# Decoder stack on one core: cross-attention output bias moved from GpSimd to TensorE, and a scaling step moved one place in VectorE's order

## The chip, the cores and the metric

The kernel runs on one core of one Trainium2 chip. The metric is the device time of one execution in microseconds (us), the median of three runs. The engines are named as in the profile: PE is TensorE (PEld its weight loads, PEq its sequencer), DVE is VectorE, ACT is ScalarE, POOL is GpSimd, SP the sync engine, which here only issues transfers.

## The reference

A pre-norm decoder of four layers on `x` of 16 x 112 x 256 (batches, tokens, channels) with a context of 16 x 375 x 256, all float32. It is computed as fourteen stages one behind the other. The change is in the second, the cross-attention of layer 0, whose share of the reference comes to this (16 heads of 64, `l2norm` over each head's 64 values):

```python
n = layernorm(x)                       # 16 x 112 x 256
h = layernorm(n) * ln1_g + ln1_b
c = layernorm(ctx_1024) * ln1_g + ln1_b
q, k, v = split(h @ wq), split(c @ wk), split(c @ wv)
q, k = l2norm(q), l2norm(k)
o = (q @ (k.T @ v))                    # linear attention, no softmax
y = n + merge(o) @ wo + bo             # then an MLP, the next stage
```

Here the kernel multiplies in another order: it makes g = cT k per batch (256 x 1024), and from it and `wv` the 64 x 64 matrix k.T v of each head.

## The kernel before

The stage is class `L0Cross` (L711 to L1031). Each engine has its own program, in the order in which it is written out by hand; they meet only at semaphores, which `Progress` counts (`step` raises one, `at` gives the value to wait for). The stage loops over eight chunks (C) of two batches (W = 2). For each chunk TensorE does, in this order:

1. `turn_context(0)`: transposes of the normed context of batch 0 (L947); transposes of `h` (L210); then, once the addition to `y` of the last chunk is done, `turn_context(1)`.
2. "wide": N = 8 products of 1024 columns (L971), i = 0 and 1 the queries of the two batches, i = 2 to 7 three blocks of keys for each. Each takes two of PSUM's eight banks, and number i takes the banks of number i - 4, so from i = 4 on it waits for `unit` i - 4.
3. For each batch u the transposes of its unit-length queries (L978), which wait for `unit` N - 4 + u, that is 4 for u = 0 and 5 for u = 1 (their banks are those of wide 4 and 5). ACT copies them out as `qT` (L903).
4. `make_g` (L986), `make_kv` (L994), `make_o` (L1003) and `project` (L1011), in the order g(0,0), g(0,1), g(1,0), kv(0), g(1,1), o(0), kv(1), project(0), o(1), project(1). `g(1,0)` waits for `unit` 7. ACT copies between them; the copies of `make_o`'s result, two for each batch, are L924.

For each wide i, ACT squares it (L898), DVE sums the squares of each head (L855) and bounds them from below (L857), POOL raises them to the power -1/2 (L794, `rn`), and DVE multiplies the wide result in PSUM by these roots (`scale(i)`, L850), which gives `unit` i. DVE's order is sum 0, sum 1, scale 0, sum 2, scale 1, and so on, with scale 6 and scale 7 behind sum 7. Then DVE does the norms of the next chunk, the context's gains, and `outputs`: `y` of the chunk plus what `project` left in PSUM (L868).

POOL, between roots and the norms' roots, adds the bias `bo` to `y` (L800), with `bo` in 112 partitions; DVE's addition L868 waits for it. The next stage adds its own bias `b2` on TensorE instead, by a matmul of a row of ones with the bias (L1709).

The weights of a stage are loaded into one of two arenas while the stage before runs; `run.arrived` says that they are there. `core.stand` only raises a counter that nobody waits for.

Of the kernel before, what the change touches and what calls it, by code (L numbers as in the profile page):

```python
# [12 lines left out]
NB, T, D = 16, 112, 256  # L13
# [118 lines left out]
def every(ap, parts):  # L132

    n = 1
    for d in ap.shape:
        n *= d
    return bass.AP(ap.tensor, ap.offset, [[0, parts], [1, n]])
# [573 lines left out]
class L0Cross:  # L711
# [7 lines left out]
    W = 2  # L719
    UNIT = 1e-24  # L720

    def weights(self, a, d):
        n = self.name + "_"
        self.wq, self.wk, self.wv = (a.load(rows(d[n + "w" + k]), 128, KD, self.I) for k in "qkv")
        self.wo = a.load(rows(d[n + "wo"]), 128, self.I // 128, D)
        self.bo = a.load(every(d[n + "bo"], T), T, D)
        self.gain_c, self.shift_c = (a.load(d[n + "ln1_" + k + "_c"], 128, KD) for k in "gb")
        self.gain, self.shift = (a.load(every(d[n + "ln1_" + k], SP_), SP_, D) for k in "gb")
        self.g = a.take(128, KD, self.I)
        self.kv = [a.take(128, self.I) for _ in range(self.W)]  # L730

    def build(self, core, run):
        nc, d, ps, H, E, I, W = core.nc, core.dram, core.ps, self.H, self.E, self.I, self.W
        sb, g = run.sbuf, self.g
        C, HP, G = NB // W, H // 2, W * ST
        N = W + G
# [3 lines left out]
        h, hT = sb("h", [T, W, D]), sb("hT", [128, W, KD * T])  # L740
# [3 lines left out]
        qT = sb("qT", [128, W, HP * T])  # L744
# [4 lines left out]
        pe = Progress(core, "tensor", ("cT0", KD), ("hT", W), ("cT1", KD), ("wide", N), ("qT", W * 2), ("g0", KD), ("g1a", 1), ("kv0", 1),  # L749
                      ("g1b", 1), ("oT0", 2), ("kv1", 1), ("out0", 1), ("oT1", 2), ("out1", 1))  # L750
# [2 lines left out]
        ve = Progress(core, "vector", ("xn", W), *lnx.steps(), ("h", W))  # L753
        ve_n = Progress(core, "vector_context", *lnc.steps(), ("gain0", ST), ("cn0", ST), ("gain1", ST), ("cn1", ST))
        ve_s, ve_m = Progress(core, "vector_sum", ("sum", N), ), Progress(core, "vector_unit", ("unit", N))
        po_y = Progress(core, "pool_y", ("bias", W))
        ve_c, ve_y = Progress(core, "vector_least", ("least", N)), Progress(core, "vector_y", ("y", W))
        po, po_n, po_r = Progress(core, "pool", ("lnxrs", 1)), Progress(core, "pool_context", ("lncrs", 1)), Progress(core, "pool_root", ("root", N))
        block = run.block
# [18 lines left out]
        @block.gpsimd  # L778
        def _(pool):
            def norm_roots(c, first=False):  # L780
                lnx.pool(pool, ve, po, c)
                if first:
                    pool.wait_ge(ve.sem, ve.at(0, "h", W - 1))
                    norm_pool(core, norm)
                    for u in range(W):
                        nc.gpsimd.memset(kv[u][:, :], 0.0).then_inc(zeroed, 1)
                else:
                    lnc.pool(pool, ve_n, po_n, c - 1)

            def unit_roots(c):  # L790
                for i in range(N):
                    pool.wait_ge(ve_c.sem, ve_c.at(c, "least", i))
                    r = height(i)
                    nc.gpsimd.tensor_tensor(rn[0:r, i], ss[0:r, i], core.mhalf[0:r, 0:H], ALU.pow).then_inc(po_r.step("root", i), 1)  # L794
            def output_bias(c):
                for u in range(W):
                    pool.wait_ge(ve.sem, ve.at(c, "h", u))
                    core.stand(pool)
                    y = core.y[0:T, W * c + u, :]
                    nc.gpsimd.tensor_tensor(y, y, self.bo, ALU.add).then_inc(po_y.step("bias", u), 1)  # L800
            norm_roots(0, True)
            pool.wait_ge(run.arrived, run.loads)
            output_bias(0)
            with pool.Fori(0, C - 1) as c:
                unit_roots(c)
                norm_roots(c + 1)
                output_bias(c + 1)
            unit_roots(C - 1)

        @block.vector  # L810
        def _(dve):
            def norms(c, first):

                if not first:
                    normed_rest(core, dve, norm)
                for u in range(W):
                    normed(core, core.y[0:T, W * c + u, :], W * c + u).then_inc(ve.step("xn", u), 1)

                def made(u):
                    dve.wait_ge(ve.sem, ve.at(c, "xn", u))  # L820
                    core.stand(dve)
                lnx.vector(dve, ve, c, lambda u, q: core.y[0:T, W * c + u, :], made)
                if first:
                    norm_vector(core, dve, norm)
                else:
                    lnc.vector(dve, ve_n, c - 1, lambda t, q: ctx[:, t, :], lambda t: dve.wait_ge(loaded[t // ST], c * DMA))
                dve.wait_ge(po.sem, po.at(c, "lnxrs"))
                core.stand(dve)
                for u in range(W):
                    lnx.apply(h[:, u], core.y[0:T, W * c + u, :], u).then_inc(ve.step("h", u), 1)  # L830
                if first:
                    return
                dve.wait_ge(po_n.sem, po_n.at(c - 1, "lncrs"))
                core.stand(dve)
                dve.wait_ge(pe.sem, pe.at(c - 1, "g1b"))
                core.stand(dve)
                for u in range(W):
                    for t in range(ST * u, ST * u + ST):
                        nc.vector.scalar_tensor_tensor(out=cn[:, t, :], in0=ctx[:, t, :], scalar=lnc.mv[:, t, 0:1], in1=self.gain,
                                                       op0=ALU.subtract, op1=ALU.mult).then_inc(ve_n.step(f"gain{u}", t % ST), 1)  # L840
                    for t in range(ST * u, ST * u + ST):
                        dve.wait_ge(ve_n.sem, ve_n.at(c - 1, f"gain{u}", t % ST))
                        nc.vector.scalar_tensor_tensor(out=cn[:, t, :], in0=cn[:, t, :], scalar=lnc.rs[:, t:t + 1], in1=self.shift,
                                                       op0=ALU.mult, op1=ALU.add).then_inc(ve_n.step(f"cn{u}", t % ST), 1)

            def unit_lengths(c):
                def scale(i):
                    r = height(i)
                    dve.wait_ge(po_r.sem, po_r.at(c, "root", i))
                    nc.vector.tensor_tensor(by_head(unit[0:r, i]), by_head(wide(i)),  # L850
                                                      rn[0:r, i].unsqueeze(2).to_broadcast([r, H, E]), ALU.mult).then_inc(ve_m.step("unit", i), 1)
                for i in range(N):
                    r = height(i)
                    dve.wait_ge(ac.sem, ac.at(c, "sq", i))
                    nc.vector.tensor_reduce(ss[0:r, i], by_head(sq[0:r, :]), AX.X, ALU.add).then_inc(ve_s.step("sum", i), 1)  # L855
                    dve.wait_ge(ve_s.sem, ve_s.at(c, "sum", i))
                    nc.vector.tensor_scalar(ss[0:r, i], ss[0:r, i], self.UNIT, None, ALU.max).then_inc(ve_c.step("least", i), 1)  # L857
                    if i >= 1:
                        scale(i - 1)
                scale(N - 1)  # L860

            def outputs(c):
                for u in range(W):
                    dve.wait_ge(pe.sem, pe.at(c, f"out{u}"))
                    dve.wait_ge(po_y.sem, po_y.at(c, "bias", u))
                    core.stand(dve)
                    y = core.y[0:T, W * c + u, :]
                    nc.vector.tensor_tensor(y, y, ps[0:T, 6 + u, 0:D], ALU.add).then_inc(ve_y.step("y", u), 1)  # L868
            norms(0, True)
            with dve.Fori(0, C - 1) as c:  # L870
                unit_lengths(c)
                norms(c + 1, False)
                outputs(c)
            unit_lengths(C - 1)
            outputs(C - 1)

# [59 lines left out]
        def _(ten):  # L936
            ten.wait_ge(run.arrived, run.loads)

            def attend(c, first):
# [33 lines left out]
                for u in range(W):  # L973
                    ten.wait_ge(ve_m.sem, ve_m.at(c, "unit", N - 4 + u))
                    for b in range(2):
                        for j in range(HP // 2):
                            k = HP // 2 * b + j
# [27 lines left out]
                        ins.then_inc(pe.step(f"oT{u}", b), 1)  # L1005

                def project(u):
                    for k in range(HP):
                        if k % (HP // 2) == 0:
                            ten.wait_ge(ac.sem, ac.at(c, f"oT{u}", k // (HP // 2)))  # L1010
                        ins = nc.tensor.matmul(ps[0:T, 6 + u, 0:D], qT[:, u, k * T:(k + 1) * T], self.wo[:, k, :], start=(k == 0), stop=(k == HP - 1))  # L1011
                    ins.then_inc(pe.step(f"out{u}"), 1)
                for m in range(KD):
                    ten.wait_ge(ac.sem, ac.at(c, "qT", 2 * m + 1))
                    make_g(0, m).then_inc(pe.step("g0", m), 1)
# [2127 lines left out]
class L2Cross:  # L3143
# [8 lines left out]
    W = H * Z  # L3152
# [1122 lines left out]
class Ahead:  # L4275
# [7 lines left out]
    def scale(self, dve, k):  # L4283
        i = self.items[k]
        self.core.nc.vector.tensor_scalar(i.s0, i.s0, i.mix[:, 0:1], None, ALU.mult).then_inc(self.mixed, 1)
# [852 lines left out]
```

## Time and profile before

| | |
|---|---|
| median of 3 runs | 3688.89 us (3686.71 to 3690.77) |
| profiled execution: its time, its span | 3690.77 us, 3689.0 us |
| PE, PEld busy, share of the span | 86%, 60% |
| DVE, ACT, POOL busy | 49%, 33%, 25% |
| granted clock of TensorE, mean | 0.926 of 2.4 GHz |
| TENSOR_TENSOR L794 (roots), 64 of them | 185.6 us, 2901 ns each |
| MATMUL L971 (wide), context part | 384 records, 592 ns each |

Times in all rows are us from the start of the span. Shares of the whole span are averages over fourteen stages, so for a change in one stage its own stretch has to be read. A float32 matmul stands in the trace as two records, and the time of one record reaches over the start of the next, since matmuls are pipelined; the distance from start to start is the cost of one in a dense stream. In the timeline, records of one line that follow each other are merged into one row (x16), and the brackets at the end hold the time that the engine had been idle and what released it ("issue" is no wait for another engine).

### The profile page before, as it was taken

Reading aid. Unit: us, or ns where it says so; the run is one execution under the profiler, and the core shown is the slowest. Engines: PE = TensorE matmul, PEld = TensorE weight load, DVE = VectorE, ACT = ScalarE, POOL = GpSimd, SP = SyncE. Lnnn points to the kernel's source line nnn. Section 1 sums busy time; section 2 is a strip of 40 time slices with the busy share of each in tenths; the row PEclk is TensorE's granted clock in tenths of the full one; section 3 lists DMA queues with packets and bytes.
Section 4 is the critical chain, followed back from the end, with each engine's and each line's share of the span. In section 5 each row is a group of like instructions: output and inputs, shape, how many; then the busy total and the mean of one; then the engine's idle time right before and its main releaser. Section 6 shows DMA issues by size and latency. Waiting matters only on the chain. (4 is left out here: it accounts for less than half of the span.)

```text
span 3689.0 us, 77646 instructions
## 1 busy us (share of the span) xinstructions
PE 3183.9 (86%) x31280; PEld 2199.2 (60%) x31280; DVE 1815.2 (49%) x4553; ACT 1203.1 (33%) x2374; POOL 914.1 (25%) x752
## 2 busy tenths in 40 slices
PE   7886999999977858879677999789996999889978
PEld 2333555555666854646444555579996885566655
DVE  7886443543233433442286666543334662355543
ACT  1222323323222413221134655422221652244332
POOL 1000442432000000422616877611111210104000
PEclk9888999999988968979888999879998999999989
DMA  4222100001033020532801111078886200121100
GB/s 148 71 57 60 38 9 17 8 8 26 24 54 24 4 43 9 157 102 68 234 19 42 33 30 29 21 269 324 334 325 218 72 2 12 47 60 52 42 9 15
DMA packets 173920, 287.25 MB, mean 78 GB/s; under 512 B 79120, under 2 KB 144197, under 8 KB 164274
## 3 DMA queue, kind: packets, MB, share of 16 engines
q1 hardware_dynamic: 166130, 262.48, 23.0%
q0 software_dynamic: 7488, 20.46, 1.7%
q8 instruction: 224, 3.67, 0.4%
q14 instruction: 78, 0.64, 0.1%
HBM read 244.49 MB, written 28.48 MB: 74 GB/s over the span
## 5 line engine op out<-in xcount | busy, mean ns | idle before, releaser
L2592 PE MATMUL ps<-L_ffn_xsT,arena 128*128 128x128 f32 x2584 | 305.0, 277 | 0.9 <-DVE L_ffn_xsT L2408 0.9
L2592 PEld LDWEIGHTS ps<-L_ffn_xsT,arena 128*128 128x128 f32 x2584 | 297.3, 193 | 3.4 <-DVE L_ffn_xsT L2408 3.2
L161 POOL TENSOR_TENSOR rstd<-nsc,mhalf 112x4 f32<-112x4 f32 (+1 forms) x24 | 40.0, 1667 | 955.8 <-DVE nsc L154 954.8
L794 POOL TENSOR_TENSOR L_xattn_rn<-L_xattn_ss,mhalf 125x16 f32<-125x16 f32 (+1 forms) x64 | 185.6, 2901 | 258.1 <-DVE L_xattn_ss L857 258.1
L3265 POOL TENSOR_TENSOR L_xattn_pT<-L_xattn_pT,L_xattn_keep 125x678 int32<-125x678 int32 x128 | 190.3, 1507 | 71.7 <-ACT L_xattn_pT L3520 71.4
L686 PE MATMUL ps<-L_attn_prod,arena 128*32 128x448 f32 (+31 forms) x672 | 157.5, 546 | 45.7 <-DVE L_attn_prod L508 45.7
L2500 ACT ACTIVATE L_ffn_silu<-ps,arena 128x128 f32<-128x128 f32 x280 | 102.8, 367 | 269.0 <-PE ps L2592 253.1
L2417 DVE SCALAR_TENSOR_TENSOR L_ffn_hT<-ps,arena,L_ffn_silu 128x128 f32<-128x128 f32 x280 | 98.0, 351 | 155.5 <-ACT L_ffn_silu L2500 155.5
L971 PE MATMUL ps<-arena,L_xattn_cT 128*125 128x512 f32 x384 | 166.1, 592 | 0.0
L508 DVE TENSOR_TENSOR L_attn_prod<-arena,L_attn_k 128x448 f32<-128x448 f32 (+10 forms) x336 | 160.5, 546 | 2.3 <-PE ps L686 2.3
L2605 PE MATMUL ps<-arena,L_ffn_hT 128*128 128x256 f32 x646 | 155.1, 384 | 7.3 <-ACT L_ffn_ys L2509 6.9
L2289 POOL DMA_INDIRECT L_ffn_rows_out<-L_ffn_ys,L_ffn_dest x78 | 79.8, 1023 | 319.7 <-DVE L_ffn_ys L2426 303.8
L986 PE MATMUL ps<-L_xattn_unit,L_xattn_cn 125*128 125x512 f32 x336 | 147.9, 597 | 3.1 <-ACT L_xattn_qT L903 3.1
L3952 DVE TENSOR_REDUCE L_xattn_low<-ps 112x1 f32<-112x375 f32 (+1 forms) x192 | 117.8, 667 | 31.7 <-PE ps L4147 31.7
L2605 PEld LDWEIGHTS ps<-arena,L_ffn_hT 128*128 128x128 f32 x646 | 117.0, 191 | 24.2 <-ACT L_ffn_ys L2509 11.5
L855 DVE TENSOR_REDUCE L_xattn_ss<-L_xattn_sq 125x16 f32<-125x1024 f32 (+1 forms) x64 | 78.1, 1220 | 107.9 <-ACT L_xattn_sq L898 107.9
L3353 DVE CUSTOM_DVE_ANT_0 y<-ps,y 112x375 f32<-112x375 f32 x256 | 124.4, 541 | 7.3 <-PE ps L3626 7.2
L971 PEld LDWEIGHTS ps<-arena,L_xattn_cT 128*125 128x125 f32 x384 | 72.1, 188 | 92.8 <-issue 92.8
L4068 ACT ACTIVATE L_xattn_pT<-ps 125x672 f32<-125x672 f32 x128 | 86.5, 728 | 115.5 <-PE ps L4157 115.5
L2284 POOL DMA_INDIRECT L_ffn_xs<-L_ffn_rows_in,L_ffn_source x78 | 78.1, 1002 | 182.0 <-DVE L_ffn_dest L2395 89.7
L1707 PE MATMUL ps<-arena,L_mlp_hT 128*112 128x256 f32 x512 | 117.9, 383 | 0.0
L898 ACT ACTIVATE L_xattn_sq<-ps 125x1024 f32<-125x1024 f32 (+1 forms) x64 | 65.5, 1023 | 155.9 <-PE ps L971 155.9
(575 smaller groups left out, 6761.8 us busy)
## 6 DMA issues: line engine op xcount, KB each, us to landing
arena<-in_L_ffn_up SPq DMA_DIRECT2D x35, 2056.0 KB, 8.1
arena<-in_L_ffn_down SPq DMA_DIRECT2D x35, 1152.0 KB, 8.4
L_xattn_ctxT<-in_ctxT SPq DMA_DIRECT2D x48, 375.0 KB, 3.6
arena<-in_L_ffn_up SPq DMA_DIRECT2D x43, 384.0 KB, 4.1
L_attn_a<-L_attn_skew SPq DMA_DIRECT2D x16, 784.0 KB, 5.8
L_xattn_ctx<-in_ctx SPq DMA_DIRECT2D x30, 375.0 KB
arena<-L_xattn_kp SPq DMA_DIRECT2D x64, 93.8 KB, 3.3
L_xattn_mask<-in_mask SPq DMA_DIRECT2D x32, 164.1 KB, 8.6
```

What stands on the lines that cost most here:

```text
L508: nc.vector.tensor_tensor(prod[:, i % RING, :, t0:T], by_batch(q[:, b])[:, :, t0:T], k[:, b, :, PAD + t0 - j:PAD + T - j], ALU.mult).then_ ...
L686: nc.tensor.matmul(by_batch(ps[32 * cg:32 * cg + 32, g % 2, 0:N4])[:, :, t0:T], self.scale[:, w:w + 32], prod[:, i % RING, :, t0:T], start ...
L794: nc.gpsimd.tensor_tensor(rn[0:r, i], ss[0:r, i], core.mhalf[0:r, 0:H], ALU.pow).then_inc(po_r.step("root", i), 1)
L971: ins = nc.tensor.matmul(ps[0:height(i), bank(i) + b, :], lhs, w[:, k, cols], start=(k == 0), stop=(k == KD - 1))
L986: ins = nc.tensor.matmul(ps[:, 4 + 2 * m + b, :], cn[:, t, m * 128:(m + 1) * 128], unit[:, W + t, b * 512:(b + 1) * 512], start=(s == 0), ...
L1707: nc.tensor.matmul(ps[0:T, 4 + u, 0:D], hT[:, i, u * T:(u + 1) * T], self.w2[:, i, :], start=(i == 0), stop=False)
L2500: ins = nc.scalar.activation(silu[:, b % 2], src, ACT.Silu, bias=self.bias(i % WU, m))
L2592: ins = nc.tensor.matmul(ps[:, 2 + b % 4, half * TS:(half + 1) * TS], self.up(i % WU, k, half * HM + m), xsT[:, i % 2, k], start=(k == 0), ...
L2605: ins = nc.tensor.matmul(ps[:, 6 + i % 2, 0:D], hT[:, i % HR, m], self.down(i % WD, m), start=(m == 0), stop=(m == HM - 1))
L3265: nc.gpsimd.tensor_tensor(p, p, keep[:, n % 2].unsqueeze(1).to_broadcast([SP_, 2, ST * TP]), ALU.mult).then_inc(po_e.step("kept", half), 1)
L3353: nc.vector.tensor_tensor_reduce(masked[:, h], ps[0:T, 4 * g + h, 0:S], drop[:, n % 2], -1.0, 3e38, ALU.add, ALU.min, low[:, i % 2, h * Z: ...
L3952: nc.vector.tensor_reduce(heads(low[:, i % 2])[:, h:h + w, 0:1], ps[0:T, b:b + w, 0:S], AX.X, ALU.max, negate=True).then_inc(ve_m.step("ma ...
```

## The change

Three things are changed in `L0Cross`. The bias `bo` is no longer added on POOL: it is loaded as one row, and `project` ends with a matmul of a row of ones with it, into the same PSUM accumulation; POOL's `output_bias` and DVE's wait for it are gone. `project` waits once, for the second of ACT's two copies, ahead of its first matmul, where it waited for each copy ahead of the half that reads it. And DVE does `scale(i - 2)` behind sum i where it did `scale(i - 1)`, with scales 5, 6 and 7 behind sum 7.

```diff
-        self.bo = a.load(every(d[n + "bo"], T), T, D)
+        self.bo = a.load(every(d[n + "bo"], 1), 1, D)
...
-        po_y = Progress(core, "pool_y", ("bias", W))
...
-            def output_bias(c):
-                for u in range(W):
-                    pool.wait_ge(ve.sem, ve.at(c, "h", u))
-                    core.stand(pool)
-                    y = core.y[0:T, W * c + u, :]
-                    nc.gpsimd.tensor_tensor(y, y, self.bo, ALU.add).then_inc(po_y.step("bias", u), 1)
             norm_roots(0, True)
-            pool.wait_ge(run.arrived, run.loads)
-            output_bias(0)
             with pool.Fori(0, C - 1) as c:
                 unit_roots(c)
                 norm_roots(c + 1)
-                output_bias(c + 1)
             unit_roots(C - 1)
...
                     nc.vector.tensor_scalar(ss[0:r, i], ss[0:r, i], self.UNIT, None, ALU.max).then_inc(ve_c.step("least", i), 1)
-                    if i >= 1:
-                        scale(i - 1)
+                    if i >= 2:
+                        scale(i - 2)
+                scale(N - 2)
                 scale(N - 1)
...
                     dve.wait_ge(pe.sem, pe.at(c, f"out{u}"))
-                    dve.wait_ge(po_y.sem, po_y.at(c, "bias", u))
...
                 def project(u):
+                    ten.wait_ge(ac.sem, ac.at(c, f"oT{u}", 1))
                     for k in range(HP):
-                        if k % (HP // 2) == 0:
-                            ten.wait_ge(ac.sem, ac.at(c, f"oT{u}", k // (HP // 2)))
-                        ins = nc.tensor.matmul(ps[0:T, 6 + u, 0:D], qT[:, u, k * T:(k + 1) * T], self.wo[:, k, :], start=(k == 0), stop=(k == HP - 1))
-                    ins.then_inc(pe.step(f"out{u}"), 1)
+                        nc.tensor.matmul(ps[0:T, 6 + u, 0:D], qT[:, u, k * T:(k + 1) * T], self.wo[:, k, :], start=(k == 0), stop=False)
+                    nc.tensor.matmul(ps[0:T, 6 + u, 0:D], core.ones[0:1, 0:T], self.bo, start=False, stop=True).then_inc(pe.step(f"out{u}"), 1)
```

## Rows read from the trace of the kernel before

**Rows 1.** Windows, first and last of seven chunks: busy us (x instructions), PEclk, DMA share.

```profile
437.00:504.50 67.50, 67.05 (x338) 37.46 (x337) 31.01 (x60) 21.15 (x32) 26.60 (x12) 1.00 0.04 12
...
841.80:909.30 67.50, 67.02 (x338) 37.27 (x336) 21.11 (x26) 21.14 (x32) 23.21 (x8) 1.00 0.00 0
```

**Rows 2.** Waits from 437 to 505 us: total us, times, longest us.

```profile
DVE L_xattn_unit L850 <- POOL L_xattn_rn L794: 1.9, 1, 1.9
...
PE ps L986 <- ACT L_xattn_qT L903: 0.4, 1, 0.4
```

**Rows 3.** Timeline of POOL, one chunk's last root and bias.

```profile
469.54 2.90 POOL L794 TENSOR_TENSOR L_xattn_rn<-L_xattn_ss,mhalf 125x16 f32<-125x16 f32 x1 [0.54 <-DVE L_xattn_ss L857]
...
479.51 1.41 POOL L800 TENSOR_TENSOR y<-y,arena 112x256 f32 x2
```

**Rows 4.** Timeline at the start of the stage.

```profile
364.94 0.83 PE L947 MATMUL ps<-ident,y 125*128 125x125 f32 x6 [1.47 <-PEq L5031]
```

**Rows 5.** Timeline of the next stage, around its bias matmul.

```profile
938.28 0.38 PE L1707 MATMUL ps<-arena,L_mlp_hT 128*112 128x256 f32 x1
...
938.59 0.47 PE L1709 MATMUL ps<-arena,ones 1*112 1x256 f32 x1
...
939.20 0.47 PE L1707 MATMUL ps<-arena,L_mlp_hT 128*112 128x256 f32 x1
```

**Rows 6.** Timeline of the end of a chunk.

```profile
493.85 0.54 ACT L924 COPY L_xattn_qT<-ps 128x448 f32<-128x448 f32 x1 [0.33 <-PE ps L1003]
...
495.80 3.71 PE L1011 MATMUL ps<-arena,L_xattn_qT 128*112 128x256 f32 x16
...
499.35 1.93 PE L1003 MATMUL ps<-L_xattn_qT,arena 128*128 128x112 f32 x16
...
501.02 3.30 PEld L1011 LDWEIGHTS ps<-arena,L_xattn_qT 128*112 128x112 f32 x16
...
501.32 0.53 ACT L924 COPY L_xattn_qT<-ps 128x448 f32<-128x448 f32 x1 [0.36 <-PE ps L1003]
...
505.07 0.42 DVE L868 TENSOR_TENSOR y<-y,ps 112x256 f32 x1 [4.80 <-PE ps L947]
...
505.77 0.64 PEld L947 LDWEIGHTS ps<-ident,L_xattn_cn 125*128 125x128 f32 x6 [0.21 <-issue]
```

**Rows 7.** Timeline of a chunk's wide part and what follows it.

```profile
452.20 1.22 DVE L850 TENSOR_TENSOR L_xattn_unit<-ps,L_xattn_rn 112x1024 f32<-112x1024 f32 x1
...
452.61 0.19 PEld L971 LDWEIGHTS ps<-arena,L_xattn_cT 128*125 128x125 f32 x1 [0.24 <-issue]
453.04 0.19 PEld L971 LDWEIGHTS ps<-arena,L_xattn_cT 128*125 128x125 f32 x1 [0.24 <-issue]
...
465.94 1.22 DVE L850 TENSOR_TENSOR L_xattn_unit<-ps,L_xattn_rn 125x1024 f32<-125x1024 f32 x1
...
466.77 1.70 PE L978 MATMUL ps<-ident,L_xattn_unit 112*128 112x112 f32 x16
...
468.91 7.56 PE L986 MATMUL ps<-L_xattn_unit,L_xattn_cn 125*128 125x512 f32 x17 [0.44 <-ACT L_xattn_qT L903]
469.29 0.17 DVE L857 TENSOR_SCALAR L_xattn_ss<-L_xattn_ss 125x16 f32<-125x16 f32 x1
469.37 1.22 DVE L850 TENSOR_TENSOR L_xattn_unit<-ps,L_xattn_rn 125x1024 f32<-125x1024 f32 x1
...
472.47 1.23 DVE L850 TENSOR_TENSOR L_xattn_unit<-ps,L_xattn_rn 125x1024 f32<-125x1024 f32 x1 [1.89 <-POOL L_xattn_rn L794]
```

**Rows 8.** Two idle gaps in other stages (timeline), each with the window behind it.

```profile
3191.10 0.90 PE L4147 MATMUL ps<-arena,L_xattn_q 32*112 32x375 f32 x8 [2.40 <-DMA L_xattn_q<-L_xattn_qp]
...
3191.00:3198.00 7.00, 6.13 (x47) 3.39 (x48) 3.23 (x7) 2.33 (x3) 0.00 (x0) 0.76 0.00 0
...
1491.17 1.97 PE L2143 MATMUL ps<-arena 128*128 128x256 f32 x8 [2.44 <-PEq L5031]
...
1491.00:1498.00 7.00, 5.75 (x34) 4.69 (x35) 3.02 (x12) 2.00 (x6) 2.75 (x3) 1.00 0.85 230
```

## Prediction

> **What bounds the kernel now.** I read three views, in this order. First the windows, to find the one stage that the diff touches (L0Cross, from about 365 to 910 us) and its rhythm. Its loop has eight chunks of two batches, and seven of them are seen as equal stretches of 67.45 us: [rows 1] has the first and the last, and 909.3 - 437.0 = 472.3 us are seven of them. The reader is to see that TensorE is busy 67.05 of 67.5 us at a granted clock of 1.00, while DVE has 31 us and POOL 27 us of work. So in this stage TensorE sets the pace: whatever is added to its stream, or makes it wait, is paid in full, and whatever is taken from DVE or POOL is worth nothing unless TensorE waits for it.
>
> Second, the waits of one chunk [rows 2]. The only wait of TensorE for another engine is 0.4 us for a copy of ScalarE. DVE does wait for a root of POOL, once, 1.9 us (the last one); nothing on TensorE waits for that.
>
> Third, the timeline of one chunk, to see what each edit moves [rows 3, 6, 7]. The "wide" matmuls i = 0 to 7 (L971) come every 3.43 us (469.37 - 465.94 between two instructions of DVE that follow them), each filling two of eight PSUM banks; number i+4 reuses the banks of number i, once `scale(i)` on DVE (L850) has read them.
>
> **The change part by part.**
>
> *The bias on POOL goes, and DVE's wait for it.* Two adds of 1.41 us together in each chunk [rows 3]. They end at 480.9 us, and the additions that need them (L868) wait for `project`, whose matmuls start at 495.80 [rows 6]; what POOL has to do in a chunk is 27 of 67.5 us. L868 itself stays as it is. Worth 0. A loss is excluded since work only leaves; the most that a gain could be is the 1.4 us itself per chunk, 11 us, if POOL were the bound, which [rows 1] excludes. The shorter load of `bo` (one row for 112) is fetched while the stage before runs, and at the start of this stage TensorE is released by the block's own branch (PEq), not by a load [rows 4]: 0.
>
> *The bias on TensorE comes: one more matmul for each batch, 1 row by 256 columns.* The same instruction stands in the stage behind, as L1709 [rows 5]. The last full matmul there starts at 938.28, the first of the bias's two records at 938.59, the next full matmul at 939.20, with its weight load not before it. So 0.92 us pass where 16 full records take 499.35 - 495.80 = 3.55 us, that is 0.22 us each [rows 6]. The bias costs 0.92 - 0.22 = 0.70 us, two in a chunk: 1.40 us. The lower bound is two ordinary records, 0.44 us each time.
>
> The Trainium skill (TensorE: Matmul & The Clock Gate, LDWEIGHTS and Back-to-back issue gap) says that a matmul's cost follows the columns and not the contraction rows; by that rule the bias would cost the lower bound, 7 us in all and not 11. The trace has 0.70 us for this very shape, and I take that.
>
> *`project(u)` waits for both halves of its input ahead of its first matmul.* For u = 0 the second copy ends at 494.39 and the matmuls start at 495.80 [rows 6]: 0. For u = 1 the weight load starts at 501.02, right behind the first copy; the second ends at 501.32 + 0.53 = 501.85. From an instruction's end to its waiting neighbour 0.08 us pass (DVE ends at 469.29 + 0.17, POOL starts at 469.54 [rows 3, 7]). So the load starts at 501.93: 0.91 us late, with nothing on TensorE left to do in between. The transposes of the next chunk stand behind it and are late by the same. The addition for u = 1 then has to be done before `turn_context(1)`: now it ends at 505.49, the load starts at 505.77 [rows 6], and both move by the same amount. 0.91 us.
>
> *`scale` moves one place back in DVE's order: `scale(i-2)` follows the sum of i, and the last three come together after sum 7.* What it can bring: DVE does not stand still for a root. In the steady part it doesn't stand still now either (only the last `scale` waits), so 0. What it costs lies with TensorE, which needs `scale(i-4)` before wide(i):
> - wide(4) needs `scale(0)`. With the change that takes the slot of today's `scale(1)`, 452.20 to 453.42 [rows 7], visible at 453.50. Today the first weight load of wide(4) starts at 452.61 and its matmul one place later, at 453.04, with the second load. The matmul is late by 0.46 us if it starts with its load, by 0.65 with the load's 0.19 before it; I take 0.55. wide(5) needs `scale(1)`, in today's slot of `scale(2)`, which ends 3.43 later, at 456.85; wide(5) is now due 3.43 us after 453.59, at 457.0: no new stall. wide(6) is fed by the sum of 4, which is itself late by 0.55, and stalls again by 0.55; wide(7) doesn't. So sum 7 and everything after it are 1.1 us late.
> - The transposes of `unit` 0 (L978) need `scale(4)`, behind sum 6: today's slot of `scale(5)`, 465.94 + 1.22, and 1.1 later: 468.26. They are done at about 469.3.
> - The transposes of `unit` 1 need `scale(5)`. Today it ends at 467.16, before they are reached. With the change it stands behind sum 7, in today's slot of `scale(6)`: 469.37 + 1.1 = 470.47, ends 471.69, seen at 471.77. This is the large one. Half of the 1.70 us of L978 follows, 0.85 us, and `make_g(0, 0)` (L986) starts at 472.6 where it starts at 468.91 today [rows 7]. So 3.7 us, and as the load behind a stall isn't ahead of its matmul, 3.75 us. Without the two stalls before it, it would be 2.65 us; with each at its upper bound, 3.95.
> - Behind it nothing gives time back: `make_g(1, 0)` needs `scale(7)`, which ends at 473.70 today and 1.1 later then, some 6 us before TensorE gets there.
>
> Sum for a chunk: 3.75 + 1.40 + 0.91 = 6.06 us, for eight 48.5 us.
>
> *TensorE's clock.* The wait for `scale(5)` leaves TensorE without a matmul from about 469.3 to 471.8, 2.4 us, in every chunk, where it has no such hole today. After a hole of 2.40 us at 3191.10 the granted clock of the next 7 us is 0.76, so (1 - 0.76) x 7 / 0.5 = 3.4 us at 1.2 GHz in place of 2.4 GHz; after one of 2.44 us at 1491.17 it is 1.00 [rows 8]. In this trace it goes both ways. A fall costs half of 3.4 us, 1.7 us, since the work behind the hole is matmuls alone. I put it at five of eight chunks: 8.5 us. The bounds are none (0) and every chunk with double the time (8 x 3.4 = 27 us).
>
> Total 48.5 + 8.5 = 57 us on the profiled execution's own 3690.77 us, 3747.8 us. That execution is 1.9 us above the median of the three, 3688.89, so the forecast for the median is 3746 us.
>
> **The rivals.**
> - *The clock stays up.* The matmul stream pauses, but too shortly to lose the clock. For it: the hole at 1491.17. Against: the one at 3191.10. 3688.9 + 48.5 = 3737 us. The Trainium skill (TensorE: Matmul & The Clock Gate, Why this matters for your kernels) counts a hole of this length as harmless, which is this rival; the trace bears it out in one of the two rows.
> - *The clock falls after every hole and stays low twice as long.* 3737 + 27 = 3764 us.
> - *The reordering is hidden.* TensorE runs so close behind DVE only in the profile, or the roots' late arrival is offset; only bias and copy wait are paid: 8 x 2.31 = 18.5 us, 3707 us. Against it: three instructions of 1.22 us on a strictly ordered DVE can't end before they start.
> - *No change*: the added matmuls lie in holes as large as themselves. [rows 1] has 0.45 us of holes in a chunk, so hardly: 3689 us.
> - *Faster.* If DVE's chain from root to `scale` were the pace, the reordering would fill the 1.9 us in which DVE waits for the last root with two other scales, and TensorE's additions would be hidden: 8 x 1.9 = 15 us less, 3674 us. It decides as soon as TensorE idles more than 1.9 us in a chunk for DVE; [rows 1, 2] show 0.45 us of idleness, none of it for DVE.
>
> **How the numbers follow.** Forecast 0.62 (its own range 3735 to 3757 us: two to eight falls of the clock, and the bounds of stall and bias), clock stays up 0.17, clock low twice as long 0.07, reordering hidden 0.08, no change 0.02, faster 0.04. For 8 in 10 I leave out the last three and a little more: the low end is the case with 2.65 us for the large stall, bias at its lower bound and no fall, 3689 + 8 x (2.65 + 0.88 + 0.91) = 3724 us, taken as 3722; the high end is 3764 us. 0.2% (7 us) is what a measurement of this kernel can tell from no change; all cases but the last two are slower by more. Faster 0.04, same 0.02, slower 0.94.
>
> **What would show it.** In the profile after: chunks of 73.5 us, or 75.2 with a fall of the clock, in place of 67.45; a wait of L978 for DVE L850 of over 2 us, once a chunk; smaller ones of L971 for L850, two a chunk; the first weight load of the second L1011 group behind the second copy of L924; a new matmul of 1x256 at 0.7 us per batch; a granted clock below 1.00 in some of the chunks; all other stages with the length that they have. I am wrong if TensorE doesn't stand still ahead of the second half of L978, or if the stages behind L0Cross change by more than a few us.

## The result, and the profile after

The changed kernel takes 3745.40 us (median of 4 runs, 3743.84 to 3748.23) against 3689.19 us (median of 4, 3686.71 to 3690.77): a ratio of 1.0154, 95% interval 1.0136 to 1.0172. It is 56 us slower. The forecast was 3746 us.

The profiled execution of the changed kernel is not one of the four: it took 3767.73 us, 22 us more than the median, with a span of 3765.9 us. So the two profiles differ by 76.9 us where the medians differ by 56. This has to be kept apart from the start: the stage of the change grew from 545.4 to 607.3 us, and all other stages together by 15 us. One that the change does not touch, the experts of layer 1, has 17.5 us more by itself, at a lower granted clock. Windows of the kernel after, first its L0Cross, then that other stage (columns: stretch, length, busy us of PE, PEld, DVE, ACT, POOL with their instructions, granted clock, DMA share, GB/s):

```profile
364.60:971.90 607.30, 571.61 (x2720) 306.24 (x2720) 241.47 (x462) 170.34 (x256) 204.60 (x82) 0.97 0.04 12
...
1656.20:1934.00 277.80, 196.70 (x910) 145.93 (x910) 90.84 (x281) 48.04 (x125) 88.98 (x92) 0.81 0.42 126
```

and the same two of the kernel before:

```profile
364.90:910.30 545.40, 538.19 (x2688) 300.62 (x2688) 241.44 (x462) 169.26 (x256) 215.57 (x98) 0.99 0.04 14
...
1594.20:1854.50 260.30, 191.44 (x910) 133.39 (x910) 89.63 (x281) 47.25 (x125) 88.74 (x92) 0.86 0.45 134
```

A second profile of the changed kernel (the first experiment below) has the experts at 259 us again, so those 17.5 us belong to one execution. The stage of the change is long in both.

Within the stage the ruler is one chunk. POOL's first small root of each chunk (L249) marks it. Timeline of POOL in the kernel after:

```profile
484.67 0.70 POOL L249 TENSOR_TENSOR L_xattn_lnx_rs<-L_xattn_lnx_ve,mhalf 112x2 f32<-112x2 f32 x1 [3.17 <-DVE L_xattn_lnx_ve L244]
...
559.80 0.70 POOL L249 TENSOR_TENSOR L_xattn_lnx_rs<-L_xattn_lnx_ve,mhalf 112x2 f32<-112x2 f32 x1 [3.17 <-DVE L_xattn_lnx_ve L244]
```

A chunk is now 75.13 us, and was 67.46 us by the same rows of the kernel before (408.15 to 475.62 us, and so on). One chunk's window answers to [rows 1]:

```profile
446.00:521.10 75.10, 71.12 (x342) 37.99 (x341) 31.01 (x60) 21.21 (x33) 25.23 (x10) 0.98 0.03 11
```

TensorE now idles 4.0 us in a chunk where it idled 0.45 us, it is busy 4.1 us longer, and its clock is no longer 1.00. DVE's work is the same 31 us; POOL has 1.4 us less, which bought nothing. The waits of that chunk (who waited for whom: us in total, times, longest) answer to [rows 2]:

```profile
PEld ps L968 <- DVE L_xattn_unit L840: 3.8, 2, 2.7
...
PE ps L968 <- DVE L_xattn_unit L840: 2.7, 2, 2.5
...
DVE L_xattn_unit L840 <- POOL L_xattn_rn L793: 0.8, 1, 0.8
...
PE ps L1000 <- ACT L_xattn_qT L914: 0.6, 1, 0.6
PE ps L961 <- DVE L_xattn_unit L840: 0.5, 2, 0.3
```

(L968 are the query transposes that were L978, L961 the wide matmuls, L1000 the projection, L840 `scale`, L914 ACT's copies ahead of the projection. The two rows of L968 are the same stops, seen once by the weight loads and once by the matmuls, and are not to be added.) DVE's wait for a root did shrink, from 1.9 to 0.8 us; the price of the order stands in the first, second and last rows. The timeline of the same chunk answers to [rows 7]:

```profile
460.18 1.22 DVE L840 TENSOR_TENSOR L_xattn_unit<-ps,L_xattn_rn 112x1024 f32<-112x1024 f32 x1
...
461.45 7.13 PE L961 MATMUL ps<-arena,L_xattn_cT 128*125 128x512 f32 x16 [0.27 <-DVE L_xattn_unit L840]
...
467.58 1.22 DVE L840 TENSOR_TENSOR L_xattn_unit<-ps,L_xattn_rn 125x1024 f32<-125x1024 f32 x1
...
468.86 7.13 PE L961 MATMUL ps<-arena,L_xattn_cT 128*125 128x512 f32 x16 [0.27 <-DVE L_xattn_unit L840]
...
474.99 1.22 DVE L840 TENSOR_TENSOR L_xattn_unit<-ps,L_xattn_rn 125x1024 f32<-125x1024 f32 x1
...
476.26 0.99 PE L968 MATMUL ps<-ident,L_xattn_unit 112*128 112x112 f32 x8 [0.27 <-DVE L_xattn_unit L840]
...
478.43 2.35 DVE L840 TENSOR_TENSOR L_xattn_unit<-ps,L_xattn_rn 125x1024 f32<-125x1024 f32 x2
...
479.70 0.98 PE L968 MATMUL ps<-ident,L_xattn_unit 112*128 112x112 f32 x8 [2.45 <-DVE L_xattn_unit L840]
```

The four stops are to be seen: TensorE stands still ahead of wide 4 (461.45) until `scale(0)` at 460.18 is done, ahead of wide 6 (468.86) until `scale(2)` at 467.58 is, ahead of the first query transposes until `scale(4)` at 474.99 is, and 2.45 us ahead of the second ones, until `scale(5)`, which is the first of the two at 478.43, has ended. Behind this hole the clock falls, in this chunk for the 3.4 us from 481.0:

```profile
474.00:481.00 7.00, 4.28 (x23) 2.41 (x22) 5.82 (x7) 2.55 (x5) 5.39 (x3) 1.00 0.00 0
481.00:484.40 3.40, 3.40 (x6) 1.34 (x5) 2.79 (x7) 0.30 (x1) 0.49 (x1) 0.50 0.00 0
484.40:500.00 15.60, 15.60 (x97) 7.84 (x96) 3.48 (x16) 2.02 (x2) 2.02 (x2) 1.00 0.00 1
```

It falls behind this hole in every one of the eight chunks: at 402.5, 481.0, 556.1, 631.2, 706.3, 781.4, 856.4 and 931.5 us. The first fall lasts 6.8 us, the others 3.4 us. Windows of the first and the last:

```profile
402.50:409.30 6.80, 5.97 (x14) 3.39 (x15) 5.95 (x14) 1.06 (x2) 3.32 (x2) 0.50 0.00 0
931.50:934.90 3.40, 3.40 (x5) 1.39 (x5) 1.31 (x2) 0.61 (x2) 0.81 (x1) 0.51 0.00 0
```

The end of the chunk answers to [rows 5, 6]: the bias and the waiting projection.

```profile
515.34 0.53 ACT L914 COPY L_xattn_qT<-ps 128x448 f32<-128x448 f32 x1 [0.36 <-PE ps L993]
...
515.93 3.71 PE L1000 MATMUL ps<-arena,L_xattn_qT 128*112 128x256 f32 x16 [0.62 <-ACT L_xattn_qT L914]
519.57 0.68 PE L1001 MATMUL ps<-arena,ones 1*112 1x256 f32 x2
```

### The profile page after: what moved, and what is told of

It is laid out like the page before. It is cut to its first block and busy times, and to the rows that moved or that the text cites. A ratio compares the mean times of both kernels' runs of the same rounds, so it can differ in the third digit from the quotient of the medians.

```text
span 3765.9 us, 77622 instructions
## 1 busy us (share of the span) xinstructions
PE 3224.3 (86%) x31312; PEld 2218.8 (59%) x31312; DVE 1817.5 (48%) x4553; ACT 1205.8 (32%) x2374; POOL 904.1 (24%) x736
## 3 DMA queue, kind: packets, MB, share of 16 engines
q8 instruction: 224, 3.67, 0.4%
## 5 line engine op out<-in xcount | busy, mean ns | idle before, releaser
L2581 PE MATMUL ps<-L_ffn_xsT,arena 128*128 128x128 f32 x2584 | 315.8, 282 | 32.4 <-DVE L_ffn_xsT L2397 19.7
L2581 PEld LDWEIGHTS ps<-L_ffn_xsT,arena 128*128 128x128 f32 x2584 | 307.2, 198 | 36.6 <-DVE L_ffn_xsT L2397 22.6
L961 PE MATMUL ps<-arena,L_xattn_cT 128*125 128x512 f32 x384 | 170.3, 596 | 4.3 <-DVE L_xattn_unit L840 4.3
L976 PE MATMUL ps<-L_xattn_unit,L_xattn_cn 125*128 125x512 f32 x336 | 159.2, 634 | 0.0
L961 PEld LDWEIGHTS ps<-arena,L_xattn_cT 128*125 128x125 f32 x384 | 69.4, 187 | 104.0 <-issue 77.4
```

What stands on the lines that cost most here:

```text
L961: ins = nc.tensor.matmul(ps[0:height(i), bank(i) + b, :], lhs, w[:, k, cols], start=(k == 0), stop=(k == KD - 1))
L976: ins = nc.tensor.matmul(ps[:, 4 + 2 * m + b, :], cn[:, t, m * 128:(m + 1) * 128], unit[:, W + t, b * 512:(b + 1) * 512], start=(s == 0), ...
L2581: ins = nc.tensor.matmul(ps[:, 2 + b % 4, half * TS:(half + 1) * TS], self.up(i % WU, k, half * HM + m), xsT[:, i % 2, k], start=(k == 0), ...
```

## The experiments

Each was timed beside the kernel before, whose median lay between 3688.7 and 3689.2 us, and the ratio is to that. The first column of times is the whole kernel; the chunk is the distance of the L249 rows in the profile of each, seven rows and so six distances. Where these differ by more than 0.03 us, two values stand there.

| kernel | median us | ratio to before (95%) | chunk us |
|---|---|---|---|
| before | 3689.2 | | 67.46 |
| changed, again | 3745.81 | 1.0146 (1.0130 to 1.0163) | 74.90 to 75.09 |
| scale order only | 3738.57 | 1.0137 (1.0123 to 1.0152) | 71.00, and 72.5 to 74.1 |
| bias only | 3696.97 | 1.0020 (1.0010 to 1.0029) | 69.03 |
| copy wait only | 3701.50 | 1.0030 (1.0018 to 1.0042) | 68.33 |
| changed, scale 5 ahead | 3712.98 | 1.0061 (1.0048 to 1.0074) | 71.13 |
| changed, narrow filler | 3776.93 | 1.0237 (1.0214 to 1.0260) | 77.06, then 82.01 |
| before, split wait | 3684.20 | 0.9987 (0.9977 to 0.9997) | 67.02 |
| bias only, 128 rows | 3689.42 | 1.0003 (0.9990 to 1.0015) | 68.32 |
| changed, dense filler | 3730.23 | 1.0119 (1.0103 to 1.0136) | 73.43 |
| before, scale 5 late | 3724.07 | 1.0107 (1.0088 to 1.0127) | 71.62 |

**The change again.**

> The changed kernel once more, beside the next three on the same chip, for its time and for a second profile: 3745 us; in the stage of the change a granted clock below 1.00 in most of the eight chunks, as the first profile has it in all eight.

3745.81 us, and L0Cross has 605.8 us at 0.97:

```profile
365.60:971.40 605.80, 569.56 (x2720) 309.00 (x2720) 241.37 (x462) 170.77 (x256) 204.45 (x82) 0.97 0.04 13
...
1653.20:1912.20 259.00, 190.91 (x910) 133.78 (x910) 89.53 (x281) 47.54 (x125) 88.73 (x92) 0.85 0.45 135
```

As in the first profile, the clock fell in all eight chunks. The first had one fall twice as long (its first distance is 76.4 us, the other five 75.13), this one has none, which accounts for most of the 1.5 us between the two stages.

**Each part alone.** First the order of the scales:

```diff
-                    if i >= 1:
-                        scale(i - 1)
+                    if i >= 2:
+                        scale(i - 2)
+                scale(N - 2)
                 scale(N - 1)
```

> The kernel before with the scale order of the change alone. Theory (order and hole): TensorE is held up 3.75 us in each of eight chunks, mostly ahead of the second half of its query transposes, and the clock falls behind some of these holes at 1.7 us each: +30 us without a fall, +38 us with five, +44 us with eight; 3719 to 3733 us. Rival (the reordering is hidden; bias and copy wait make the loss): 3689 us. Rival (faster, because DVE no longer waits for a root): 3674 us.

It is slower by 49 us, more than was expected; both rivals are out. Its chunks show why one number doesn't do. Timeline of POOL of that kernel:

```profile
407.34 0.70 POOL L249 TENSOR_TENSOR L_xattn_lnx_rs<-L_xattn_lnx_ve,mhalf 112x2 f32<-112x2 f32 x1 [3.17 <-DVE L_xattn_lnx_ve L244]
478.34 0.70 POOL L249 TENSOR_TENSOR L_xattn_lnx_rs<-L_xattn_lnx_ve,mhalf 112x2 f32<-112x2 f32 x1 [3.17 <-DVE L_xattn_lnx_ve L244]
550.79 0.70 POOL L249 TENSOR_TENSOR L_xattn_lnx_rs<-L_xattn_lnx_ve,mhalf 112x2 f32<-112x2 f32 x1 [3.17 <-DVE L_xattn_lnx_ve L244]
621.79 0.70 POOL L249 TENSOR_TENSOR L_xattn_lnx_rs<-L_xattn_lnx_ve,mhalf 112x2 f32<-112x2 f32 x1 [3.17 <-DVE L_xattn_lnx_ve L244]
695.89 0.70 POOL L249 TENSOR_TENSOR L_xattn_lnx_rs<-L_xattn_lnx_ve,mhalf 112x2 f32<-112x2 f32 x1 [3.17 <-DVE L_xattn_lnx_ve L244]
```

71.00, 72.45, 71.00 and 74.10 us: the shortest are 3.54 us over 67.46 and hold the waits alone, the others a fall of the clock, some of them twice as long. TensorE has the same hole of 2.45 us in all eight chunks of this kernel, and the clock falls behind six of them: for 3.4 us at 472.9, 691.4 and 838.2, for 6.8 us at 616.3, 763.1 and 909.9 us. (The one at 472.9 starts 0.5 us before its hole ends and so costs less than the others of its length.) In the profiled execution the stage is 587.0 us, 41.6 over before; the other 8 us of the difference of the medians are then outside of it.

Then the bias (POOL's additions go as in the change), and the wait:

```diff
...
-                        ins = nc.tensor.matmul(ps[0:T, 6 + u, 0:D], ..., start=(k == 0), stop=(k == HP - 1))
-                    ins.then_inc(pe.step(f"out{u}"), 1)
+                        nc.tensor.matmul(ps[0:T, 6 + u, 0:D], ..., start=(k == 0), stop=False)
+                    nc.tensor.matmul(ps[0:T, 6 + u, 0:D], core.ones[0:1, 0:T], self.bo, start=False, stop=True).then_inc(pe.step(f"out{u}"), 1)
```

> The kernel before with the bias moved from GpSimd to a matmul of one row on TensorE, and nothing else. Theory: 16 matmuls at 0.70 us, 11 us, 3700 us. By the columns alone they would be 16 x 0.44 = 7 us, 3696 us. Rival (the bias on GpSimd had been in somebody's way): 3689 us or less.

```diff
+                    ten.wait_ge(ac.sem, ac.at(c, f"oT{u}", 1))
                     for k in range(HP):
-                        if k % (HP // 2) == 0:
-                            ten.wait_ge(ac.sem, ac.at(c, f"oT{u}", k // (HP // 2)))
```

> The kernel before with the single wait for both copies ahead of the projection, and nothing else. Theory: 0.91 us in each chunk, all at the second batch, 7 us, 3696 us. Rival (the wait is hidden, since the matmuls reach the second half late enough): 3689 us, and the loss of the change is then all in the order and the bias.

In their chunks, 69.03 and 68.33 us, the bias costs 1.57 us and the wait 0.87 us, both at a clock of 1.00. The three parts add up: 3.54 + 1.57 + 0.87 = 5.98 us, and a chunk of the changed kernel without its fall is 75.13 - 1.71 - 67.46 = 5.96 us over before. (1.71 us is half of the 3.4 us at half the clock; the dense filler below measures the same chunk without a fall, 73.43 us, 5.97 over before.) Their whole times are a poorer measure: +7.8 us for the bias, where the chunks give 12.6, and +12.3 for the wait, where they give 7.0. Stages that neither touches moved by several us: the stage behind the MLP (class `L0Kron`) has 342.3 us in the profile of the kernel with the bias alone and 349.8 in that with the wait alone, against 346.8 before.

**Scale 5 ahead of sum 7**, in the changed kernel:

```diff
-                    if i >= 2:
+                    if 2 <= i < N - 1:
                         scale(i - 2)
+                    if i == N - 2:
+                        scale(N - 3)
                 scale(N - 2)
```

> The changed kernel, but scale 5 stands ahead of sum 7 instead of behind it; scales 0 to 4 stay one place later, and 6 and 7 come last. Theory: the hole of 2.4 us in front of the second half of the query transposes goes, down to what scale 4 and 5 back to back leave (the first is seen by TensorE as now, the second 1.2 us later, behind 0.85 us of transposes): of 3.75 us in a chunk some 1.5 us stay, and the clock falls nowhere in this stage. So 8 x (1.5 + 2.31) = 30 us over before, 3719 us, 26 us under the changed kernel. Rival (the loss is the two earlier stalls and the matmuls, and the hole costs only its own overlap): about 3735 to 3745 us, with the clock as low as in the changed kernel.

33 us of the 56 are gone by the place of one instruction, where 26 were expected. The chunk is 71.13 us, 3.67 over before; less bias and wait (2.44) that leaves 1.23 us, net, for the two wide stalls and the first transposes. The second transposes follow the first (both in one row, L970 here) without a stop, and the clock is up (timeline and window of that kernel):

```profile
469.38 2.12 PE L970 MATMUL ps<-ident,L_xattn_unit 112*128 112x112 f32 x16 [0.27 <-DVE L_xattn_unit L840]
...
440.00:511.10 71.10, 69.28 (x341) 37.39 (x340) 30.91 (x60) 21.20 (x33) 25.21 (x10) 1.00 0.03 11
```

**Scale 5 late, alone**, in the kernel before:

```diff
-                    if i >= 1:
-                        scale(i - 1)
+                    if i >= 1 and i != N - 2:
+                        scale(i - 1 if i < N - 1 else N - 3)
+                scale(N - 2)
                 scale(N - 1)
```

> The kernel before with one scale moved: scale 5 stands behind sum 7, all others where they were. Theory: no stall of the wide matmuls and none of the first query transposes; TensorE waits ahead of the second ones alone, 2.65 us in a chunk, and the hole of nearly 3 us costs the clock most times: chunks of 70.1 us, or 71.8 with a fall; 8 x 2.65 = 21 us to 35 us over before, 3710 to 3724 us. Rival (the loss of the reordering lies in the wide part, through scales 0 and 2): 3689 to 3695 us.

The counterpart. No wide matmul waits (L972 here), TensorE stops once, ahead of the second transposes (L979), the clock falls behind this in all eight chunks, and the chunk is 71.62 us in each of six distances:

```profile
450.06 20.76 PE L972 MATMUL ps<-arena,L_xattn_cT 128*125 128x512 f32 x48
470.66 0.93 PE L979 MATMUL ps<-ident,L_xattn_unit 112*128 112x112 f32 x8
474.53 1.08 PE L979 MATMUL ps<-ident,L_xattn_unit 112*128 112x112 f32 x8 [2.94 <-DVE L_xattn_unit L850]
...
475.30:478.70 3.40, 3.40 (x7) 1.47 (x6) 2.65 (x6) 0.87 (x2) 1.02 (x1) 0.50 0.00 0
```

71.62 - 67.46 - 1.71 = 2.45 us is what the wait costs. The row has 2.94 us of idleness, but the 0.44 us that TensorE waited for a copy behind these transposes ([rows 2, 7]) are gone in return, since the copy is done by then. (That the hole of the changed kernel is 2.45 us long as well is chance: there the first transposes are themselves late.) With the order alone at 3.54 us, 1.1 us are left for the other stalls; scale 5 ahead of sum 7 gave 1.23 for them. One late instruction of 1.22 us costs 35 us of the kernel's time.

**A filler in the hole**, to tell the clock from the wait. First attempt:

```diff
                 for u in range(W):
+                    if u == 1:
+                        ten.wait_ge(ac.sem, ac.at(c, "qT", 1))
+                        for _ in range(24):
+                            nc.tensor.matmul(ps[:, 4, 0:64], core.ident[:, :], core.ident[:, 0:64], start=True, stop=True)
                     ten.wait_ge(ve_m.sem, ve_m.at(c, "unit", N - 4 + u))
```

> The changed kernel with 24 small matmuls more in each chunk (48 records of 64 columns, some 1.6 us), in the hole ahead of the second half of the query transposes; their result is thrown away. They end before scale 5 does, so no wait gets shorter or longer. Theory (the hole costs the clock beside its own length): the granted clock stays at 1.00 in the stage, and with all eight falls avoided the stage is 8 x 1.7 = 14 us shorter, though TensorE has more to do; in the time 9 to 14 us less than the changed kernel, 3731 to 3737 us. Rival (the clock has nothing to do with the hole): the same low clock, 3745 us or more. Structural part left: 48.5 us over before.

The expectation missed: 3776.93 us. I had counted 0.033 us for a record of 64 columns; behind a weight load of 128 columns each takes 0.11, so the filler took 5.4 us and outlasted the hole. So it doesn't test the forecast, but it says something of the clock (last section). The second attempt has two matmuls of 448 columns:

```diff
+                        for _ in range(2):
+                            nc.tensor.matmul(ps[:, 4, 0:448], core.ident[:, :], self.wq[:, 0, 0:448], start=True, stop=True)
```

> The changed kernel with two matmuls more in each chunk (four records of 448 columns, about 1.5 us), in the hole ahead of the second half of the query transposes, behind the copies of the first; their result is thrown away. They should end before scale 5 does. Theory (the hole costs the clock beside its own length): the clock stays up in the stage, chunks of 73.4 us in place of 75.1, 8 x 1.7 = 14 us less than the changed kernel where that one has a fall in every chunk, 3732 us in the middle. Rival (the clock falls for another reason): chunks of 75.1 us or more.

Timeline and windows of that kernel:

```profile
474.49 1.77 PE L967 MATMUL ps<-arena,ident 128*128 128x448 f32 x4 [0.72 <-ACT L_xattn_qT L893]
476.22 0.99 PE L972 MATMUL ps<-ident,L_xattn_unit 112*128 112x112 f32 x8
...
440.00:513.40 73.40, 71.00 (x345) 38.10 (x344) 30.99 (x60) 21.24 (x32) 25.21 (x10) 1.00 0.03 11
```

All chunks are 73.43 us at a clock of 1.00: with more to do, TensorE is 1.7 us faster in each. No wait got shorter, as the second transposes start 3.44 us behind the first here (which start at 472.78) and in the changed kernel (476.26 to 479.70). The stage has 592.5 us against 605.8 and 607.3, and the median is 15.6 us below that of the changed kernel. That settles it: what holds the chunk at 75.1 us is the clock behind the hole.

**The shape of the bias**, as 128 rows of it, each times a 128th, in the kernel with the bias alone:

```diff
-        self.bo = a.load(every(d[n + "bo"], 1), 1, D)
+        self.bo = a.load(every(d[n + "bo"], 128), 128, D)
...
+        part = sb("part", [128, T])
...
+                    nc.gpsimd.memset(part[:, :], 1 / 128).then_inc(zeroed, 1)
...
-                    nc.tensor.matmul(ps[0:T, 6 + u, 0:D], core.ones[0:1, 0:T], self.bo, ...)
+                    nc.tensor.matmul(ps[0:T, 6 + u, 0:D], part[:, 0:T], self.bo, ...)
```

> The kernel with the bias alone moved to TensorE, but as a matmul of 128 rows (each with the bias, times a 128th) instead of one row. Theory (the one-row shape costs 0.70 us where a full one costs 0.44, since its weight load and the next are not ahead of their matmuls): the stage is 16 x 0.26 = 4 us shorter than with one row, 3693 us in all where that one has 3697. Rival (a matmul costs by its columns, whatever the rows): the same time as with one row.

The chunk falls from 69.03 to 68.32 us: 0.43 us for a full matmul (0.86 in two), 0.785 for one of a single row. Over the stage that is 5.7 us, where 4 were expected, and the rival, the same time for both, is out. Timeline of this kernel, then of the one with one row:

```profile
437.02 0.39 PEld L1003 LDWEIGHTS ps<-arena,L_xattn_part 128*112 128x112 f32 x2
...
437.24 0.59 PE L1003 MATMUL ps<-arena,L_xattn_part 128*112 128x256 f32 x2
437.67 0.81 PE L938 MATMUL ps<-ident,L_xattn_cn 125*128 125x125 f32 x6
```

```profile
438.36 0.27 PEld L1001 LDWEIGHTS ps<-arena,ones 1*112 1x112 f32 x2 [0.34 <-issue]
...
438.37 0.68 PE L1001 MATMUL ps<-arena,ones 1*112 1x256 f32 x2
438.98 0.86 PE L936 MATMUL ps<-ident,L_xattn_cn 125*128 125x125 f32 x6
```

The weight load of the full bias starts 0.22 us ahead of its matmul, that of the one-row bias 0.01 us, so the latter's matmul begins late. The next work starts 0.43 us behind the start of the full bias and 0.61 behind that of the one-row bias.

**The copy wait of g, split**, from the one wait of TensorE in [rows 2]:

```diff
                 def make_g(u, m):
                     for b in range(2):
+                        if u == 0:
+                            ten.wait_ge(ac.sem, ac.at(c, "qT", 2 * m + b))
...
-                    ten.wait_ge(ac.sem, ac.at(c, "qT", 2 * m + 1))
                     make_g(0, m).then_inc(pe.step("g0", m), 1)
```

> The kernel before, where make_g for the first batch waits for the copy of each half of the queries' transposes ahead of the half that overwrites it, in place of both ahead of its first matmul. Theory (TensorE sets the pace, and its one wait of 0.44 us in a chunk is paid in full): 8 x 0.44 = 3.5 us less, 3686 us. Rival (other waits come up in its place): 3689 us.

3684.20 us, 0.13% under before with an interval that ends at 0.9997. The chunk is 67.02 us, 0.44 us under before as expected; TensorE is busy nearly all of it, and g follows the transposes at once:

```profile
466.14 1.70 PE L978 MATMUL ps<-ident,L_xattn_unit 112*128 112x112 f32 x16
467.84 12.71 PE L988 MATMUL ps<-L_xattn_unit,L_xattn_cn 125*128 125x512 f32 x29
```

## Why the prediction came out as it did

- **TensorE sets the pace of the stage, so the work taken from POOL and the wait taken from DVE are worth nothing.** Right. POOL has 1.4 us less and DVE waits 1.1 us less for its root in each chunk, and no chunk got shorter by it.
- **The bias, 1.40 us in a chunk.** Too small by 0.17: 1.57 us, from the kernel with the bias alone. My ruler ended where the next matmul starts. That matmul starts together with its weight load and so lasts longer itself (0.47 against 0.38 us in [rows 5]), which makes about 0.70 + 0.09 = 0.79 us each. The rule of the Trainium skill (TensorE: Matmul & The Clock Gate, LDWEIGHTS and Back-to-back issue gap), by which columns alone count, holds for the 128-row form, 0.43 us, and not for the one-row form beside full ones, where the measured 0.785 decides.
- **The copy wait, 0.91 us.** 0.87 us.
- **The order of the scales, 3.75 us.** 3.54 us. Place and form are right: two stalls among the wide matmuls, then the hole, 2.4 us long by the forecast and 2.45 in the row. The wide stalls were put at 1.1 us and are 0.43 and 0.54 in the timeline after: sixteen records take 7.30 and 7.41 us there where they take 6.87 in the kernel before. The first transposes are late by another 0.53 us; the forecast did not price this stop, and it adds nothing, since `scale(5)` ends no later for it. The hole's part of the cost was put at 2.65 us and is 2.45 by itself.
- Together 6.06 us were forecast and 5.96 measured, 48.5 and 47.7 us for eight chunks.
- **The clock falls in five of eight chunks.** This step missed: it fell in all eight, in both profiles of the changed kernel, and its term is 8 x 1.71 = 13.7 us and not 8.5. The price of one fall was right. The rival in which the clock stays up is refuted for this loop: a hole of 2.45 us cost the clock in 16 chunks of 16. The Trainium skill (TensorE: Matmul & The Clock Gate, Why this matters for your kernels) counts a hole of this length as harmless, and here the measurement decides. In the loop with the order alone, the same hole of 2.45 us let two chunks of eight keep the clock and three lose it for twice as long, so it depends on more than the length of the hole; on what, no run here shows.
- **Nothing else changes.** Within single executions this isn't so. The stages outside L0Cross took 3143.6 us in the profile before and 3158.6, 3141.6 and 3125.2 in those of the changed kernel, of its repetition and of the dense filler, so the forecast's own sign of being wrong, a change of more than a few us there, stands in the first of them and not in the second. The terms in the stage, 47.7 + 13.7 = 61.4 us, are more than the 56 us between the medians. So that the forecast came out within a us is luck: a term that was 5 us too small met a remainder that was about 5 us shorter elsewhere. Why that remainder differs from kernel to kernel was not tried and stays open. Part of where it lies can be seen: `L0Kron`, which no edit touches, has 346.8 us before, 345.8 in the changed kernel, 338.9 with the dense filler and 350.2 with the order alone, at a granted clock of 0.83, 0.83, 0.84 and 0.81.
- **The range.** The upper end of the forecast's own range, 3757 us, is not what its terms give: eight falls and the upper bound of the stalls come to 3753 us.

## What to carry to other kernels

Before a consumer on a slack engine is moved back by one place, look at who reads its result: an engine that is full pays for each late result, and the last items of a pipeline pay most, since there the delayed ones come in a row behind the last producer. Count a hole in a saturated TensorE with what the clock does behind it, here 2.45 us and 1.71 us more. And where an edit sits in a loop, measure the loop's period in the profile: here it settles 0.1 us in 67, while the time of the whole kernel wanders by as much as the smaller edits cost.

## What the hardware showed beyond that

The clock can fall without a hole in TensorE's work. In the kernel with the narrow filler (64 columns behind each weight load of 128) TensorE never stands still for more than 0.72 us in a chunk. Its first three distances, 77.06 us, hold no fall. In the fourth chunk the clock fell 2.5 us behind the start of the filler and stayed down through 10.3 us in which TensorE was busy throughout:

```profile
633.48 8.26 PE L967 MATMUL ps<-ident 128*128 128x64 f32 x48 [0.72 <-ACT L_xattn_qT L893]
...
636.00:646.30 10.30, 10.30 (x40) 8.39 (x40) 6.56 (x24) 1.06 (x2) 3.02 (x3) 0.50 0.00 0
646.30:650.00 3.70, 3.70 (x10) 1.71 (x9) 0.00 (x0) 0.02 (x1) 0.00 (x0) 1.00 0.00 0
```

It fell again at 717.9 and at 799.8 us; the three distances between marks that hold these falls are 82.01 us. The dense filler of four wide records, in the same hole and with the same 0.72 us ahead of it, kept the clock at 1.00 in all chunks. So a busy TensorE was not enough to keep the clock here; why it fell in three chunks and not in the three before them, no run shows.
